# The last norm chunk's variance inside the first feed-forward, and an earlier decision of the next step

### Which function is being tuned?

```python
# reference, cut to what matters
x = x + conv(_ln_c(x))              # local attention over 7 x 7 windows, 16 block pairs
t = _to_tokens(x)
t = t + ffn_scan(_ln_t(t))          # the part below
return _from_tokens(t, x)

def _ln_t(v, eps=1e-05):            # "the norm": over the 64 channels of a token
    m = jnp.mean(v, axis=-1, keepdims=True)
    s = jnp.var(v, axis=-1, keepdims=True)
    return (v - m) / jnp.sqrt(s + eps)

def step(h, p):                     # 33 steps, most of which do nothing
    op = jnp.argmax(h[0, 0, :NOPS])
    q = h @ p['wq'][op]
    k = h @ p['wk'][op]
    v = h @ p['wv'][op]
    attn = jax.nn.softmax(jnp.einsum('bqd,bkd->bqk', q, k) * scale, axis=-1)
    y = jnp.einsum('bqk,bkd->bqd', attn, v) @ p['wo'][op]
    h = jnp.where(p['am'][op], y, h)
    z = jax.nn.relu(h @ p['w1'][op] + p['b1'][op]) @ p['w2'][op] + p['b2'][op]
    h = jnp.where(p['fm'][op], z, h)
    return (h, None)
```

### Which lines change?

The first feed-forward's TensorE program takes in the variance product of norm chunk 3, behind its first up product; ScalarE takes in the root and the load of its Exp table; VectorE's reciprocal stands behind its first relu. Filler matmuls, variance, root and table load of chunk 3 stand in `finish_norm`, which is done where the first event isn't a feed-forward alone. In every feed-forward the transpose of the first token's row stands ahead of `down(1)`, behind a wait for VectorE's first relu of chunk 1 (whose source has the same bank), and VectorE decides behind its relus of chunk 1, not of chunk 2.

```diff
--- before.py
+++ after.py
@@ -178,9 +178,9 @@
 
 
             name = eng.engine.name
-            op, entry, step, cur, last, stride, am, fm, alone, other, n_att, n_ffn, event = (
+            op, entry, step, cur, last, stride, am, fm, alone, n_att, n_ffn, event = (
                 eng.alloc_register(f"{name}_{k}")
-                for k in "op entry step cur last stride am fm alone other n_att n_ffn event".split())
+                for k in "op entry step cur last stride am fm alone n_att n_ffn event".split())
             for reg in (n_att, n_ffn, event, cur):
                 eng.reg_mov(reg, 0)
 
@@ -226,15 +226,14 @@
                 eng.reg_alu(alone, am, 1, op=ALU.logical_shift_left)
                 eng.reg_alu(alone, fm, alone, op=ALU.bitwise_and)
                 eng.reg_alu(alone, fm, alone, op=ALU.subtract)
-                if finish_norm:
-                    eng.reg_alu(other, alone, 2, op=ALU.bitwise_xor)
-                    with eng.If(eng.snap(other, min_val=0, max_val=2) > 0):
-                        finish_norm()
                 with eng.If(eng.snap(alone, min_val=0, max_val=2) > 0):
                     do_section(first or feed_forward, n_ffn)
                     eng.reg_add(event, event, 1)
                     if not loads_itself:
                         load_next()
+                if finish_norm:
+                    with eng.Else():
+                        finish_norm()
                 eng.reg_mov(last, step)
 
 
@@ -581,12 +580,12 @@
 
             pe.wait_ge(S["mixed"], NPAIR)
             centre(3, 7)
-            keep_busy(6, 1)
             pe.wait_ge(S["h_ready"], 3)
-            variance(1, 3)
-            keep_busy(6, 2)
 
             def finish_norm():
+                keep_busy(6, 1)
+                variance(1, 3)
+                keep_busy(6, 2)
                 spread(1, 3)
 
 
@@ -751,6 +750,8 @@
                     mm.then_inc(S["hid_down"], 1)
 
                 up(0, 0)
+                if first:
+                    variance(1, 3)
                 up(0, 1)
                 if first:
                     up(1, 0)
@@ -765,8 +766,9 @@
                 up(2, 1)
                 pe.wait_ge(S["h_ready"], chunks + 5)
                 up(2, 0)
+                pe.wait_ge(S["relu_dve"], 8 * f + 3)
+                turn_row(6)
                 down(1)
-                turn_row(6)
                 up(3, 1)
                 pe.wait_ge(S["h_ready"], chunks + 6)
                 pe.wait_ge(S["decided"], a + f + 2)
@@ -919,8 +921,10 @@
             root_three()
             copy_turned(15)
             square(1, 3)
-            root(1, 3)
-            load_table(ACT.Exp)
+
+            def finish_norm():
+                root(1, 3)
+                load_table(ACT.Exp)
 
             def attention(a, f, ev, row):
                 base = act.snap(NT * a)
@@ -1023,19 +1027,23 @@
                                          ACT.Identity, bias=w2p[:, 2 * C + 2:2 * C + 3]
                                          ).then_inc(S["h_ready"], 1)
 
+                if first:
+                    root(1, 3)
                 for t in range(4):
                     relu(t, 0)
                     if first and t == 1:
                         act.wait_ge(S["h_ready"], 4)
                         store(0)
                     relu(t, 1)
+                    if first and t == 0:
+                        load_table(ACT.Exp)
                     if t > 1 or (t == 1 and not first):
                         store(t - 1)
                 if first:
                     load_next(1)
                 store(3)
 
-            run(attention, feed_forward, None, partial(feed_forward, first=True), True)
+            run(attention, feed_forward, finish_norm, partial(feed_forward, first=True), True)
 
 
         @block.vector
@@ -1327,14 +1335,14 @@
                     dve.wait_ge(S["h_ready"], chunks + 5 + t)
                     nc.vector.tensor_tensor(osum[:, s], h2[:, s], x2f[:, s], ALU.add).then_inc(S["summed"], 1)
 
-                if first:
-                    inverse(1, 3)
                 for t in range(4):
                     relu(t, 0)
+                    if first and t == 0:
+                        inverse(1, 3)
                     relu(t, 1)
                     if first and t == 0:
                         scale(1, 3, "h_ready")
-                    if t == 2:
+                    if t == 1:
                         decide(a + f + 1, 6, ev)
                     if t > 0:
                         add_up(t - 1)
```

### What did one profiled run look like?

How to read it: one execution, slowest core, us unless ns; L and a number is a source line. 1 busy time by engine, 2 the same in 40 slices (tenths; PEclk the granted TensorE clock), 3 DMA queues, 4 the chain that set the end, 5 groups by cost and what they waited for, 6 DMA issues and landing times.

```text
span 240.6 us, 5412 instructions
## 1 busy us (share of the span) xinstructions
PE 223.1 (93%) x1995; PEld 153.9 (64%) x1996; DVE 157.0 (65%) x288; ACT 158.3 (66%) x310; POOL 26.2 (11%) x37
## 2 busy tenths in 40 slices
PE   7978989999899988999999999999999999998991
PEld 3347667666676665433576777888888888885320
DVE  1147636676866663664769999897679778753642
ACT  2573653476778784654579978789877777772641
POOL 9600231111212106200000000000000000000000
PEclk9999999999999999999999999999999999999998
DMA  6600000000010000000100000000000000000016
GB/s 141 149 0 5 0 1 4 3 0 0 4 33 3 1 3 0 0 4 11 34 0 4 0 3 0 3 1 3 0 3 0 3 0 1 3 3 0 0 29 147
DMA packets 3151, 3.60 MB, mean 15 GB/s; under 512 B 1077, under 2 KB 2229, under 8 KB 3126
## 3 DMA queue, kind: packets, MB, share of 16 engines
q1 hardware_dynamic: 2486, 2.59, 4.9%
q10 hardware_dynamic: 544, 0.66, 1.1%
q0 software_dynamic: 96, 0.00, 0.0%
HBM read 2.21 MB, written 1.05 MB: 14 GB/s over the span
## 4 chain that ended last, share of the span: by engine, by line
PE 74%; ACT 11%; DVE 9%; issue 5%; DVEq 0%; ACTq 0%
PE ps L681 12%; PE ps L667 11%; PE ps L646 11%; PE ps L734 6%; PE ps L748 6%; PE ps L509 4%; PE ps L497 3%; PE ps L471 3%; PE ps L381 3%; DVE negmax L1143 2%; ACT prob L866 2%; PE ps L346 2%; PE ps L627 1%; PE ps L425 1%; PE ps L486 1%
## 5 line engine op out<-in xcount | busy, mean ns | idle before, releaser
L1001 ACT COPY arena<-ps 128x1024 f32<-128x1024 f32 x32 | 32.4, 1012 | 15.8 <-PE ps L667 15.7
L646 PE MATMUL ps<-h_st,g_st 128*128 128x512 f32 x128 | 38.7, 424 | 0.7 <-ACT late L949 0.4
L1240 DVE TENSOR_REDUCE negmax<-ps 128x1 f32<-128x1024 f32 x32 | 38.4, 1217 | 1.4 <-PE ps L646 1.3
L949 ACT ACTIVATE late<-ps,negmax 128x1024 f32<-128x1024 f32 x32 | 35.9, 1122 | 5.0 <-DVE negmax L1240 4.4
L667 PE MATMUL ps<-eye,late 128*128 128x128 f32 x256 | 33.5, 274 | 0.6 <-DVE late L1250 0.2
L667 PEld LDWEIGHTS ps<-eye,late 128*128 128x128 f32 x256 | 29.1, 140 | 6.9 <-DVE late L1250 2.7
L681 PE MATMUL ps<-arena,late 128*64 128x128 f32 x512 | 31.5, 276 | 1.1 <-ACT arena L1001 1.1
L866 ACT ACTIVATE prob<-ps,negmax 128x308 f32<-128x308 f32 x32 | 16.4, 517 | 22.4 <-DVE negmax L1143 22.4
L681 PEld LDWEIGHTS ps<-arena,late 128*64 128x64 f32 x512 | 27.6, 137 | 3.8 <-issue 2.2
L646 PEld LDWEIGHTS ps<-h_st,g_st 128*128 128x128 f32 x128 | 21.8, 188 | 8.9 <-issue 3.2
L1250 DVE TENSOR_SCALAR late<-late,rinv 128x1024 f32<-128x1024 f32 x32 | 24.1, 754 | 1.1
(11 more groups left out here) (125 smaller groups left out, 317.7 us busy)
## 6 DMA issues: line engine op xcount, KB each, us to landing
out<-osum SPq DMA_DIRECT2D x8, 128.0 KB, 2.4
x<-in_x SPq DMA_DIRECT2D x2, 256.0 KB, 5.4
x<-in_x ACTq DMA_DIRECT2D x2, 256.0 KB, 5.9
onehot<-in_key_onehot SPq DMA_DIRECT2D x2, 133.0 KB, 2.8
w1d<-in_ffn_w SPq DMA_DIRECT2D x4, 64.0 KB, 2.2
w2p<-in_ffn_pack SPq DMA_DIRECT2D x2, 65.5 KB, 2.1
spread_w<-in_spread_mat SPq DMA_DIRECT2D x4, 32.0 KB, 5.8
mean_w<-in_mean_mat SPq DMA_DIRECT2D x1, 96.0 KB, 2.3
```

The lines of the kernel that those rows point to most:

```text
L646: mm = nc.tensor.matmul(ps[:, 2 * h + c, :], g_st[:, b2, h, q0:q0 + P], h_st[:, b2, h, part, c * 512:c * 512 + 512], start=(part == 0), st ...
L949: nc.scalar.activation(pr[:, n % 2, :], ps[:, 2 * (n % 2):2 * (n % 2) + 2, :], ACT.Exp, bias=negmax[:, 0, n % 2:n % 2 + 1], accum_out=rows ...
L1001: nc.scalar.copy(prt[:, n // 8 % 2, n % 2, :, q0:q0 + P], ps[:, bank:bank + 2, :].rearrange("p b (c q) -> p (b c) q", c=4)).then_inc(S["s_ ...
L1240: nc.vector.tensor_reduce(negmax[:, 0, n % 2:n % 2 + 1], ps[:, 2 * (n % 2):2 * (n % 2) + 2, :], mybir.AxisListType.XY, ALU.max, negate=Tru ...
```

### How long did it take before?

| what | before |
|---|---|
| time, median of 3 runs | 242.87 us (242.84 to 243.87) |
| span of the profiled execution, first to last instruction | 240.6 us (its own time isn't listed apart from the three) |
| mean granted TensorE clock | 0.996 |
| TensorE matmul busy | 223.1 us, 93% |
| VectorE busy | 157.0 us, 65% |
| ScalarE busy | 158.3 us, 66% |
| GpSimd busy | 26.2 us, 11% |
| chain that ended last | PE 74%, ACT 11%, DVE 9%, issue 5% |
| first feed-forward, first matmul | 96.7 us |
| attention, first matmul | 112.2 us |
| second feed-forward, first matmul | 220.4 us |

### What was expected?

TensorE was taken to set the pace from 93.4 us to the attention; 1.4 us from the norm plus 0.2 us from the earlier decision make 1.6 us, 242.87 - 1.6 = 241.3 us, range 240.7 to 242.4 us.

### What happened to the run time?

The kernel needs nearly the same time, 0.44% less.

| what | before | after |
|---|---|---|
| time, median of 20 runs each | 242.86 us | 241.80 us |
| ratio after to before, 95% interval | | 0.9956 (0.9938 to 0.9975) |
| time again, beside other runs of before (26 and 12 runs) | 242.68 us | 242.59 us, ratio 0.9992 (0.9966 to 1.0019) |
| span, median of the executions that list one (92 and 31) | 240.6 us | 239.5 us |
| span and time of the profiled execution | 240.6 us | 239.7 us, 241.76 us |

The span is 1.1 us shorter, or 0.9 us in the two profiled executions. The time is 1.06 us shorter in the first set of runs and only 0.1 us in the second. One of the 20 executions of the kernel after took 260.24 us at a mean clock of 0.852; it is in the median, but neither in the ratio nor in the spans.

A forecast was written before the change was run, and what follows sets the result against it.

The forecast's parts named there:

- The first up product needs neither variance nor fillers, so they are what is saved.: First feed-forward's start: up(0,0) waits only for the third scale, not for square, variance (0.43 us) or four fillers (1.06 us).
- Start of the feed-forward, 1.9 us earlier: First up product, up(0,0), can start at about 94.8 us, not 96.77, with 0.3 us for register work and branch.
- The variance product behind the first up product costs 0.5 us, so 1.4 us are left, and the spread doesn't wait.: Norm chunk 3: variance behind up(0,0) costs 0.43 us plus some 0.1 us switching; 1.4 us left; spread's turn about 98.0.
- The earlier decision gains 0.1 us per feed-forward.: Around down(1) and up(3,0): transpose ahead of down(1), up(3,0) waits for second store; 0.1 us per feed-forward, 0.2 us in all.
- All of it reaches the end.: Later stages are one chain, so the whole 1.6 us comes off 242.87 us, giving 241.3 us.
- The way to the other side: without fillers the clock falls.: Before the branch TensorE idles, clock drops for feed-forward's first 3 us, which take 3 us longer: 244.3 us; slower's chance 0.05.
- The milder one: the branch costs 1.7 us, thus 242.6 us.: Branch into the feed-forward costs 1.7 us, as SyncE's way from decision to first store suggests; then about 242.6 us.
- The outcome held likeliest: Whole kernel's time faster by over 0.5%, chance 0.60; within 0.5% had 0.35, slower 0.05.

The follow-up runs named there:

- the decision part alone: Kernel before with only the transpose moved ahead of down(1) and the decision made earlier, the norm and its fillers as before; 242.83 us, ratio 1.0008.
- the norm part alone: Kernel after with transpose and decision put back where they stood before, so only the change to the norm is made; 242.46 us, ratio 0.9996.

### Why was the forecast right, and which of its steps were not?

The forecast was 1.6 us less (1.4 from the norm, 0.2 from the earlier decision), range 240.7 to 242.4 us. The time came to 241.80 us, 1.06 us less than 242.86, and the span is 1.1 us shorter.

**The main cause.** The kernel before made TensorE wait for the square of norm chunk 3 and only then do the register work, branch and indices that lead into the first feed-forward. That work ran from 95.34 to 96.71, 1.0 us of it behind the variance product, and it set when the first up product could start. The change puts it behind an earlier wait, that on the third scale, where it starts 1.05 us earlier (counted from the start of the last centring product), and, with one branch less, makes it 0.79 us long where it was 1.37 us: together the 1.62 us by which the first up product came earlier. Of these the variance product behind it takes back 0.56 us, and 0.9 us reach the end of the span. With before's order of products and both branches kept, and only the waits and the variance product moved behind the branches, the first down product came 1.08 us earlier, as much as with the whole norm part (1.07 us).

**"The first up product needs neither variance nor fillers, so they are what is saved."** Right in the data's order, wrong in the price. The chain showed 1.06 us of fillers, and I took them as removable time. With the two fillers taken out alone, nothing moved: the first up product stood 3.33 us behind the start of the last centring product, with and without. They only ran beside what the sequencer did anyway. The chain of waits follows the engine's busy stretches, and filler work without a consumer hid that the sequencer was what took the time.

**Start of the feed-forward, 1.9 us earlier.** It was 1.62 us. The term that was mis-sized is the register work and branch behind the wait: 0.3 us estimated, 0.59 us measured as idle of TensorE (0.79 us from the wait's end to the first weight load, less 0.20 us beside the centring product); with the wait moved behind it, the first down product came 0.58 us earlier. The Trainium skill (Advanced Engine Details and Errata, Control Flow Timing) gives about 51 ns for a plain branch and about 108 ns for one with a comparison. The trace agrees for the branch into the feed-forward, 0.10 us in the kernel after, but other branches with a comparison took 0.25 and 0.07 us in the kernel before and 0.19 us at the end of the first feed-forward in the kernel after. Most of the 0.79 us is the register arithmetic around the branch, six instructions.

**"The variance product behind the first up product costs 0.5 us, so 1.4 us are left, and the spread doesn't wait."** The cost was right: of the 1.62 us gained at the start, 1.06 us are left at the spread's first matmul (99.39 before, 98.29 after, less 0.04 us by which the centring product started earlier), so 0.56 us. The weights of the spread were loaded only at 98.08, when VectorE's reciprocal (97.07 to 98.02) was done, 0.2 us later than the cadence of 0.43 us asks for, but the last up product was still running, and the matmuls followed it without a gap. What is missing of the 1.4 us is the 0.3 us of the start. Where the product stands pays only once the register work is hidden: with that work hidden, the first down product came 5.48 us behind the centring product's start with variance ahead of the first up product, and 4.83 us with variance behind it (there the first up product also waits for an earlier scale, worth 0.08 us). In the change as it stands, which exposes the register work, it came at 5.49 us.

**"The earlier decision gains 0.1 us per feed-forward."** It loses 0.09 us in each: 0.2 us of gain were forecast and 0.2 us of loss came, 0.4 us of error. The transpose costs its 0.2 us wherever it stands. The wait that remains, on the second store, I had right, but not what stands behind it: with the wait on the decision behind that on the store, a register instruction for its value and one more wait instruction run after the store's end, and the next product starts 0.20 us behind the store; with the two in the other order both have run before, and it is 0.05 us, which gave back 0.19 and 0.18 us. In that order the earlier decision does gain 0.09 us in the second feed-forward.

**"All of it reaches the end."** Nearly, in the span: 0.96 us at the attention, less 0.09 us in the second feed-forward, is the 0.9 us between the two profiled spans. SyncE issues the first store of the output at 229.63 instead of 232.50 us, but the last ones wait for the last sum (236.45 and 235.55 us), so that gives nothing.

**The way to the other side: without fillers the clock falls.** It didn't: 1.00 granted from 94 to 112 us in the kernel after and in the one with fillers taken out alone.

**The milder one: the branch costs 1.7 us, thus 242.6 us.** It didn't: all the sequencer's work behind the wait took 0.79 us. That the second set came to 242.59 us has another cause, the time beyond the span, told in the last section.

The range held in the first set, partly by luck. Both errors of size (0.3 us and 0.4 us) went the same way, and the sum without them, 0.9 us, is what the spans show. In the second set 242.59 us lies just above the range's upper end of 242.4 us. The outcome held likeliest, faster by over 0.5% (0.60), didn't come: it was 0.44% in the first set and 0.1% in the second, which the interval doesn't tell from nothing.

### What carries over to other kernels?

Register work, branches and index arithmetic of an engine run ahead only as far as the engine's next wait: put waits behind them, directly before the instruction that needs them, above all where filler work conceals the place. Of several waits ahead of one instruction, put the one that ends last at the end, so that the register work for the others is done by then. A branch less in that place is worth something too: the change's seven instructions took 0.79 us where eleven had taken 1.37 us. Before counting a filler in the chain of waits as a saving, take it out alone.

### What did the runs show of the hardware that I had not expected?

TensorE's sequencer starts its register instructions about 0.1 us apart, though each is recorded as 0.03 to 0.06 us long: seven with one branch took 0.79 us, eleven with two took 1.37 us. With the wait on the scale moved behind them they ran beside the last centring product, and the first up product followed it without a gap (1.13 us behind its start, where it was 1.71 us).

What stands behind the wait that ends last is exposed even if it waits for nothing: with the wait on the store first and that on the decision second, the two weight loads were 1.01 to 1.04 us apart in all twelve feed-forwards of six traces; with the two waits in the other order it was 0.86 us in all six of three traces.

The time can exceed the span by more than a constant. In the kernel before it exceeded it by 2.0 to 2.15 us in all 92 executions that list both. In the kernels that hold the norm part or one like it, 42 of 116 executions exceeded it by 2.66 to 3.61 us (median 3.24 us), and six more by 2.33 to 2.44 us; with the decision part alone, or the fillers alone taken out, none of 24 did. For the kernel after it was 11 of 31: its second set, with 7 of 12, gave a time only 0.1 us under before, with the same span of 239.5 us as the first, where it was 4 of 19. The DMA view from 236 to 245 us shows a trait of it. With the norm part alone (span 240.2 us, time 243.67 us):

```profile
core 0 of [0], span 240.2 us
DMA  2888992018798950000000000000030000000000
GB/s 64 209 191 219 209 209 64 36 46 200 182 228 191 200 119 0 0 0 0 0 0 0 0 0 0 0 0 0 0 73 0 0 0 0 0 0 0 0 0 0
...
q8 instruction: 1, 0.02, 0.9%
```

The kernel after (span 239.7 us, time 241.76 us):

```profile
core 0 of [0], span 239.7 us
DMA  7896204896971000000000000000000000000000
GB/s 164 210 218 155 64 0 109 200 228 182 237 173 37 0 0 0 0 0 0 0 0 0 0 0 0 0 0 0 0 0 0 0 0 0 0 0 0 0 0 0
```

In the first, one packet of the instruction queue q8 moves at about 242.6 us, when the outputs have long gone out. Of the twelve profiled executions of changed kernels, the five with such a late packet are the five in which the time exceeded the span by 2.9 us or more. The Trainium skill (Runtime: NRT & Kernel Launch, Instruction fetch mechanics) says that a taken branch to a page which isn't held forces a fetch before the engine goes on. The trace agrees in that a page is fetched at the end of the program; that the branch out of the loop causes it, and why only the kernels with an earlier first feed-forward have it, was not tried and stays open.

With the norm part alone the two small products at the head of the attention came late (1.41 us idle, 0.81 us before), which cost 0.15 us there. The trace shows what the sequencer does on the way to them: at the end of the first feed-forward it jumps over the other arm of the branch, 0.19 us long and 0.25 us till the next instruction (111.33 to 111.58). The kernel before, whose branch has no other arm, hasn't this jump. A run with the jump alone taken out was not made.
